# A recommendation tower rewritten: ten tables picked by matmul instead of seven, dot products transposed by VectorE straight from PSUM

## The diff under test

Ten tables are picked (SELECTED) and 16 gathered. For the first pair only six of the ten are picked; the rows of the other four are gathered into early_rows for its two tiles, and those tables are loaded and split while the second pair is being picked. The late gathers of the last pair go. The rows to be gathered form four equal groups of four. ScalarE, not VectorE, copies turned rows out of PSUM (place_rows). The dot products of a tile fill two PSUM banks in two steps of 64 samples, not four of 32; ScalarE no longer evicts them, and VectorE transposes them from PSUM (make_z). Picks alternate between two PSUM banks, turned pairs have a bank of their own, and tables come padded to 128 partitions through three staging buffers that the MLP's weights take over later. The broadcast of indices (ids_b) has one buffer and comes in five pieces of two tables.

The core of the diff:

```diff
-SELECTED = [0, 7, 8, 10, 14, 17, 18]
+SELECTED = [0, 7, 8, 10, 14, 17, 18, 19, 22, 23]
-LATE = SELECTED[5:]
-STAGES = 4
+STAGES = 3
-GROUP_SIZES = [4, 4, 4, 4, 2, 1]
-GRAMS = 4
+NE = 4
+N0 = NS - NE
+EARLY = SELECTED[N0:]
+GROUP = 4
+IDS = 2
+GRAMS = 2
...
 sync
-            def load_ids_b(i):
-                sp.dma_start(ids_b[:, i % 2, :, :], ids_selected[:, bass.ds(i * N, N)]
-                             .rearrange("(a t) n -> a t n", a=1).to_broadcast([CR, NS, N]))\
-                    .then_inc(ids_b_in[i % 2], 16)
+            def load_ids_b(i, k):
+                h = slice(k * IDS, (k + 1) * IDS)
+                sp.dma_start(ids_b[:, h, :], ids_selected[h, i * N:(i + 1) * N]
+                             .rearrange("(a t) n -> a t n", a=1).to_broadcast([P, IDS, N]))\
+                    .then_inc(ids_b_in[k], 16)
...
 gpsimd
+            for t in range(NT):
+                u = t % 2
+                if t < 2:
+                    pool.wait_ge(ids_in[t], 16)
+                    for n in range(NE):
+                        fetch(early_rows[:, u, n, :], t, NF + n, EARLY[n], early_in[u])
+                for g, (a, b) in enumerate(GROUPS):
+                    if t >= 2:
+                        pool.wait_ge(turned, turn_no(t - 2, g) + 1)
+                    for s in range(a, b):
+                        fetch(rows[:, u, s - S0, :], t, s - S0, FETCHED[s - S0], rows_in[u][g])
...
 tensor
+            def gram_blocks(t, c):
+                u = t % 2
+                if c == 0:
+                    pe.wait_ge(turn_taken, turn_no(t, NG - 1) + 1)
+                    pe.wait_ge(staged_taken, t + 1)
+                if t > 0:
+                    pe.wait_ge(z_turned, t)
+                for j in range(GB):
+                    for s in range(QUADS):
+                        p = (c * GB + j) * QUADS + s
+                        m = pe.matmul(gram_ps[s * SUB:s * SUB + F, c, j * F:(j + 1) * F],
+                                      feat[:, u, p, :], feat[:, u, p, :], start=True, stop=True)
+                m.then_inc(grammed, 1)
+            def pick(i, o):
+                k = pick_no(i, o)
+                if i <= 1:
+                    pe.wait_ge(high_done, o + 1)
+                    pe.wait_ge(low_done, o + 1)
+                pe.wait_ge(onehot_done, k + 1)
+                if k >= 2:
+                    pe.wait_ge(pick_taken, k - 1)
+                for c in range(CHUNKS):
+                    for q in range(PARTS):
+                        m = pe.matmul(pick_ps[:, k % 2, 0:N], parts[:, o, q, c * D:(c + 1) * D],
+                                      onehot[:, k % RING, c, :], start=(c == 0 and q == 0),
+                                      stop=(c == CHUNKS - 1 and q == PARTS - 1))
+                m.then_inc(picked, 1)
...
 vector
-            def place_rows(i, u, g, first=False):
-                dve.tensor_copy(feat[:, u, :, a:b],
-                                turn_ps[:, turn_bank(u, g, first), 0:(b - a) * P]
-                                .rearrange("d (s p) -> d p s", p=P)).then_inc(turn_taken, 1)
+            def split_table(o):
+                table = tables_s[o % STAGES]
+                dve.wait_ge(table_in[o], 16)
+                if o > 0:
+                    dve.wait_ge(high_done, o)
+                    dve.wait_ge(low_done, o)
+                dve.tensor_scalar(leading.bitcast(U32), table.bitcast(U32), LEADING, None, ALU.bitwise_and)\
+                    .then_inc(leading_done, 1)
+                dve.wait_ge(leading_done, o + 1)
+                dve.tensor_tensor(parts[:, o, 1, :], table, leading, ALU.subtract).then_inc(low_done, 1)
+            def make_z(t):
+                dve.wait_ge(grammed, GRAMS * (t + 1))
+                blocks = gram_ps[:, :, 0:GB * F].rearrange("p c (j g) -> p g c j", j=GB)
+                if t > 0:
+                    dve.wait_ge(pairs_done, t)
+                dve.transpose(z[:, 0:F, :], blocks)
+                dve.transpose(z[:, F:F + K_MAX, :], blocks[:, 0:K_MAX, :, :]).then_inc(z_turned, 1)
+                dve.wait_ge(z_turned, t + 1)
+                flat = z[:, :, :].rearrange("p g f -> p (g f)")
+                diagonals = bass.AP(flat.tensor, flat.offset + SUB,
+                                    [list(flat.ap[0]), [SUB, K_MAX], [SUB + 1, F]])
+                dve.tensor_copy(pairs[:, t % 2, :, :], diagonals).then_inc(pairs_done, 1)
...
 scalar
-            def keep_grams(i, u, c):
-                t = act.activation(gram[:, u, :, c * GB:(c + 1) * GB],
-                                   gram_ps[:, c % 2, 0:GB * F].rearrange("p (j g) -> p g j", j=GB), ACT.Copy)
+            def keep_pick(i, o):
+                k = pick_no(i, o)
+                act.wait_ge(picked, k + 1)
+                if i > 0 and o == 0:
+                    act.wait_ge(staged_taken, 2 * i)
+                act.activation(staged[:, 1 + o, :], pick_ps[:, k % 2, 0:N], ACT.Copy).then_inc(pick_taken, 1)
+            def place_rows(t, g):
+                a, b = (S0 - NE, S0) if g < 0 else GROUPS[g]
+                k = turn_no(t, g)
+                act.wait_ge(turned, k + 1)
+                act.activation(feat[:, t % 2, :, a:b],
+                               turn_ps[:, k % BANKS, :].rearrange("d (s p) -> d p s", p=P), ACT.Copy)\
+                    .then_inc(turn_taken, 1)
+            def place_staged(t):
+                i, u = t // 2, t % 2
+                slots = 1 + (N0 if i == 0 else NS)
+                act.wait_ge(pick_taken, pick_no(i, slots - 1))
+                act.wait_ge(staged_in, 16 * (i + 1))
+                act.activation(feat[:, u, :, 0:slots],
+                               staged[:, 0:slots, u * P:(u + 1) * P].rearrange("d s p -> d p s"), ACT.Copy)\
+                    .then_inc(staged_taken, 1)
...
```

More of the change, by code:

```diff
@@ L43, with turn_no, pick_no @@
 QUADS = P // SUB
-ROWS = 1000
 CHUNKS = 8
-CR = ROWS // CHUNKS
 PARTS = 2
 LEADING = 0xFFFFF000
-STAGES = 4
+STAGES = 3
 RING = 3
 NS = len(SELECTED)
-NL = len(LATE)
-NE = NS - NL
 NF = len(FETCHED)
 S0 = 1 + NS
-GROUP_SIZES = [4, 4, 4, 4, 2, 1]
-GROUPS = [(S0 + sum(GROUP_SIZES[:g]), S0 + sum(GROUP_SIZES[:g + 1])) for g in range(len(GROUP_SIZES))]
+NE = 4
+N0 = NS - NE
+EARLY = SELECTED[N0:]
+GROUP = 4
+GROUPS = [(S0 + g, S0 + g + GROUP) for g in range(0, NF, GROUP)]
 NG = len(GROUPS)
-assert GROUPS[-1][1] == F
-GRAMS = 4
+assert GROUPS[-1][1] == F and NE == GROUP
+IDS = 2
+BANKS = 2
+GRAMS = 2
 GB = SUB // GRAMS
[L65 to L88, removed]
+def turn_no(t, g):
+    return t * NG + g + min(t + 1, 2)
+def pick_no(i, o):
+    return o if i == 0 else N0 + (i - 1) * NS + o
 def pair_rows():
@@ L160, in tower @@
[L160 to L167, removed]
+        y = sb("y", [P, NT], F32)
+        yt = sb("yt", [NT, P], F32)
+        turn_ps = psum("turn_ps", [P, BANKS, 512])
+        gram_ps = psum("gram_ps", [P, GRAMS, 512])
@@ L174, in tower @@
+        ids_b_in = [sem(f"ids_b_in{k}") for k in range(NS // IDS)]
         staged_in = sem("staged_in")
@@ L284, in _ @@
[L284 to L289, removed]
+            load_ids(1, slice(1, NT))
+            load_ids_b(0, 1)
+            load_table(2)
+            load_ids_b(0, 2)
+            load_table(3)
+            load_dense(0)
+            for o in range(4, NS):
+                load_table(o)
+                if o >= N0 - 1 and o - N0 + 1 < NS // IDS:
+                    k = o - N0 + 1
+                    if k * IDS < N0:
+                        sp.wait_ge(onehot_done, pick_no(0, k * IDS + IDS))
+                    load_ids_b(1, k)
@@ L292, in _ @@
-            load_w2(1)
-            after_rows(1, 0, 3)
             sp.dma_start(w3s[:, :], w3.to_broadcast([P, H2])).then_inc(mlp_in, 16)
             sp.dma_start(b2s[:, :], b2.to_broadcast([P, H2])).then_inc(mlp_in, 16)
[L296 to L302, removed]
+            for i in range(NP):
+                if i + 1 < NP:
+                    sp.wait_ge(staged_taken, 2 * i + 2)
+                    load_dense(i + 1)
+                if i == 0:
+                    sp.wait_ge(turned, turn_no(1, -1) + 1)
+                else:
+                    sp.wait_ge(hidden, i * C1)
+                load_zt(i)
+                if i + 2 < NP:
+                    for k in range(NS // IDS):
+                        sp.wait_ge(onehot_done, pick_no(i + 1, k * IDS + IDS))
+                        load_ids_b(i + 2, k)
@@ L338, in _ @@
[L338 to L342, removed]
         @block.tensor
         def _(pe):
[L346 to L352, removed]
-                    t = pe.transpose(turn_ps[:, bank, (s - a) * P:(s - a + 1) * P],
-                                     rows[:, u, s - S0, :], ident[:, :])
-                t.then_inc(turned, 1)
@@ L357, in gram_blocks, with turn_rows @@
-            def gram_blocks(i, u, c, last=False):
-                if c == 0:
-                    pe.wait_ge(turn_taken, group_turn(i, u, NG - 1) + (BANKS + 1))
-                    pe.wait_ge(staged_taken, i * 2 + (u + 1))
```

(193 more changed lines are left out.)

563 lines of the change are left out of this document (137 added, 426 removed).

## What the kernel has to compute

```python
combined = jnp.concatenate([dense_output[:, None, :], embeddings], axis=1)   # [2048, 27, 128]
interactions = jnp.einsum('bfd,bgd->bfg', combined, combined)
iu, ju = jnp.triu_indices(27, k=1)
z = jnp.concatenate([dense_output, interactions[:, iu, ju]], axis=1)
h = jnp.concatenate([z, r_dense_output], axis=1)                              # 607 wide
h = jnp.maximum(h @ W_top1 + b_top1, 0.0)                                     # 512
h = jnp.maximum(h @ W_top2 + b_top2, 0.0)                                     # 256
y = h @ W_top3
...
```

## The kernel as it stood

| what | value |
|---|---|
| time, median of 3 | 418.22 us (416.21 to 418.38) |
| profiled execution, its own time | 417.03 us, span 415.2 us |
| TensorE matmul busy | 314.9 us (76%), of it 17.65 us in the first 50 us |
| TensorE weight load busy | 277.6 us (67%) |
| VectorE busy | 256.7 us (62%) |
| ScalarE busy | 99.3 us (24%) |
| GpSimd busy | 295.8 us (71%), 308 gathers of rows |
| mean granted TensorE clock | 0.93 |
| DMA | 36.10 MB, mean 87 GB/s |

### Profiler output for the unedited kernel

How to read it: one execution, slowest core, us unless ns; L and a number is a source line. 1 busy time by engine, 2 the same in 40 slices (tenths; PEclk the granted TensorE clock), 3 DMA queues, 4 the chain that set the end, 5 groups by cost and what they waited for, 6 DMA issues and landing times.

```text
span 415.2 us, 13014 instructions
## 1 busy us (share of the span) xinstructions
PE 314.9 (76%) x5733; PEld 277.6 (67%) x5733; DVE 256.7 (62%) x657; ACT 99.3 (24%) x184; POOL 295.8 (71%) x315
## 2 busy tenths in 40 slices
PE   0146568897999894989949896889939697777776
PEld 0046567786898784868838775778838586656576
DVE  3058757985976793578735794478736586344242
ACT  1013315115122411152101411042201521402021
POOL 6777777777777777777777777777777777777500
PEclk9999867998999998799969999699978999969899
DMA  5654455762254226322462216422472222222200
GB/s 114 113 172 156 152 132 142 191 117 80 58 105 102 66 58 122 83 59 66 85 124 53 67 52 113 97 53 65 83 118 61 68 57 67 53 58 53 58 3 1
DMA packets 22140, 36.10 MB, mean 87 GB/s; under 512 B 5714, under 2 KB 15674, under 8 KB 22084
## 3 DMA queue, kind: packets, MB, share of 16 engines
q0 software_dynamic: 9856, 20.20, 24.2%
q1 hardware_dynamic: 12228, 15.06, 12.0%
HBM read 35.24 MB, written 0.01 MB: 85 GB/s over the span
## 4 chain that ended last, share of the span: by engine, by line
POOL 30%; PE 25%; DMA 16%; issue 13%; DVE 11%; SPq 3%; ACT 0%; POOLq 0%; DVEq 0%
POOL rows L318 29%; DMA feat<-tbl 9%; DVE onehot L601 8%; DMA rows<-tbl,idx 7%; PE pick_ps L389 7%; PE gram_ps L369 6%; PE turn_ps L353 4%; PE mlp_ps L402 3%; PE mlp_ps L421 2%; SPq L237 2%; DVE feat L626 2%; PE pick_ps L421 1%; POOL late_rows L318 1%; PE mlp_ps L404 1%; PE turn_ps L379 1%
## 5 line engine op out<-in xcount | busy, mean ns | idle before, releaser
L318 POOL DMA_INDIRECT rows<-tbl,idx x304 | 291.2, 958 | 93.6 <-issue 88.7
L389 PE MATMUL pick_ps<-onehot,parts 125*128 125x256 f32 x864 | 126.5, 303 | 27.1 <-DVE onehot L601 13.6
L601 DVE TENSOR_SCALAR onehot<-ids_b,row_id 125x256 fp32r<-125x256 int32 x432 | 132.8, 379 | 10.7 <-DMA ids_b<-ids_selected 10.7
L389 PEld LDWEIGHTS pick_ps<-onehot,parts 125*128 125x128 f32 x864 | 115.7, 206 | 32.2 <-issue 26.7
L626 DVE COPY feat<-turn_ps 128x512 f32<-128x512 f32 (+1 forms) x90 | 52.1, 590 | 113.5 <-PE turn_ps L353 113.5
L353 PE MATMUL turn_ps<-ident,rows 128*128 128x128 f32 x304 | 54.7, 300 | 51.8 <-DMA rows<-tbl,idx 46.4
L353 PEld LDWEIGHTS turn_ps<-ident,rows 128*128 128x128 f32 x304 | 38.3, 151 | 59.0 <-DMA rows<-tbl,idx 38.4
L369 PEld LDWEIGHTS gram_ps<-feat 128*32 128x32 f32 x4096 | 48.5, 116 | 31.5 <-issue 25.4
L369 PE MATMUL gram_ps<-feat 128*32 128x27 f32 x4096 | 57.0, 201 | 15.8 <-issue 10.5
L770 ACT ACTIVATE gram<-gram_ps 128x216 f32<-128x216 f32 x64 | 22.3, 350 | 107.6 <-PE gram_ps L369 106.2
L793 ACT ACTIVATE staged<-pick_ps 128x256 f32<-128x256 f32 x54 | 20.7, 382 | 102.8 <-PE pick_ps L389 102.8
(11 more groups left out here) (38 smaller groups left out, 114.9 us busy)
## 6 DMA issues: line engine op xcount, KB each, us to landing
ids_b<-ids_selected SPq DMA_DIRECT2D x8, 875.0 KB
rows<-tbl,idx POOLq DMA_INDIRECT x304, 2.8
feat<-tbl SPq DMA_DIRECT2D x7, 500.0 KB
staged<-dense_t SPq DMA_DIRECT2D x8, 128.0 KB
zt<-dense_t SPq DMA_DIRECT2D x8, 128.0 KB, 2.8
w1z<-w_pairs SPq DMA_DIRECT2D x3, 234.0 KB
w1ab<-w_dense SPq DMA_DIRECT2D x2, 256.0 KB
w2s<-w SPq DMA_DIRECT2D x2, 256.0 KB
```

The lines of the kernel that those rows point to most:

```text
L318: pool.indirect_dma_start(to, None, tables[table], bass.IndirectOffsetOnAxis(ap=idx[:, t, n:n + 1], axis=0))\
L389: m = pe.matmul(pick_ps, parts[:, o, q, c * D:(c + 1) * D], onehot[:, o % RING, c, :], start=(c == 0 and q == 0), stop=(c == CHUNKS - 1 an ...
L601: t = dve.tensor_scalar(onehot[:, o % RING, c, :], ids_b[:, i % 2, o, :], row_id[:, c:c + 1], None, ALU.is_equal)
```

## Timing with the edit

Change in run time: +21.0%.

The kernel after takes 504.65 us (502.7 to 508.4), the kernel before 417.37 us beside it: a ratio of 1.210, with a 95% interval of 1.201 to 1.219. The change makes it slower by a fifth; 405 us had been forecast.

A forecast was written before the change was run, and what follows sets the result against it. TensorE was taken to replace GpSimd's gathers as the bound: 342 us busy plus 63 us idle (about 29 at the start, 8 splitting tables, 18 in pairs, 8 in the tail) gave 405 us, range 392 to 422.

The forecast's parts named there:

- The gathers stop being the pace: GpSimd: 264 gathers are left of 308, at 1.25 us each 330 us, so TensorE sets the pace instead.
- 314.9 us become 357 us busy: TensorE's busy time: 352 more pick matmuls add 50 us, 44 fewer row transposes take off 8 us.
- 15 us back from the clock: TensorE: without pauses for gathered rows its clock stays up, which saves 15 us and leaves 342 us busy.
- 3 us idle per pair: TensorE idles 3 us per pair of tiles while ScalarE evicts and places the picks, 18 us in all.
- About 29 us idle at the start and 8 while the last four tables are split: TensorE's idle time at the head: about 29 us, with smaller index load and six tables first; 8 us for later splitting.
- 8 us in the tail: TensorE idles 8 us in the tail, which overlaps fewer matmuls.
- The way in which it could get slower: In-order queues: TensorE loses 7 us per pair to ScalarE, clock keeps dipping, about 430 us; chance of slower 0.17.
- Direct transposition from PSUM buys nothing: VectorE and ScalarE both stay below TensorE, so transposing straight from PSUM alone should gain nothing.

## Looking back

### Why the prediction was wrong

**The main cause.** About half of the slowdown, 44.5 of 87 us, is the number of partitions to which the indices of the picked tables are broadcast: a DMA copies a table's 256 indices of a pair, one row of 1 KB, to every partition. The new kernel pads its tables to 128 partitions and broadcasts to 128; the old one used 125. With 125 partitions from the third pair on, and nothing else changed, the new kernel took 460.1 us instead of 504.7; with 128 the old one took 428.9 us instead of 417.3.

What these loads delay is TensorE's next instructions, which come as DMA packets of 16 KB. In each of five pairs TensorE stood still for 8 to 11 us in the middle of matmuls that wait for nothing; every time such a packet started within 1 us of the end of the load, TensorE went on 1.3 to 1.5 us after it had landed, and the clock stood at 1.2 GHz at the end of the pause and for some us behind it. With 125 partitions these packets went out in the middle of the load, and no pause over 2.6 us was left in the pairs.

Why they are held back is open. To 125 partitions, 5 or fewer of the load's packets were in flight for 85 to 91% of the time, at 46 to 52 ns each (median of a load); to 128, 14 or more were in flight for 11 to 69% of the time, at medians of 60 to 182 ns. The load got hardly faster (1,003 packets in 15.7 us before, 896 in 11.8 us after, 64 against 76 per us). But slow packets alone do not explain the pauses: in the old kernel with 128 partitions the longest, of 9.5 us, came with a median of 46 ns. And that packets slow each other because they read the same 1 KB rows is argued, not shown. The page DMA: Bandwidth & Descriptors of the Trainium skill says in "Why a DMA increments its semaphore by 16 and not by 1" that the number of engines is the largest one up to 16 that divides the slowest dimension of both sides, which is 5 for 125 and 16 for 128; the packets in flight agree. Its advice in "Rules for kernel authors" to use all 16 engines is the opposite of what paid here.

**The other half.** With 125 partitions 43 us of span are left over the kernel before: 13.0 up to the second pair (108.9 against 95.9 us) and 32.0 in the six pairs from the second to the seventh (51.1 us each against 45.8), with 2.0 less in the tail. In the pairs it is the work that ten tables put on TensorE: 43.9 us busy a pair against 38.0 before. With three tables' picks cut to one matmul each, on top of a kernel without the later broadcasts, the time fell from 456.9 to 434.0 us. The idle time did not make up for it: 43.5 us in the six pairs against 46.9 before. Of the 46.9 the waits for gathered rows were 30.5 us; these are gone, but others came. Of the 43.5, 26.6 us in 18 pauses end within 1.6 us after a packet of instructions has landed, against 7.0 us in 9 pauses before; that is read from the trace, and no run took it away. At the head the trace shows a pause of the long kind (7.1 us in the first tile's gram blocks, where the loads still went to 128 partitions in every variant of the new kernel) and VectorE waiting 9.5 us for the weights w_dense, whose load now comes after the last table; neither was taken away in a run, so what each costs is read and not shown.

**Point by point.**

- "The gathers stop being the pace": right. GpSimd waited 101.6 us for TensorE.
- "314.9 us become 357 us busy": 356.1 us were measured, with some luck. The price of a pick was taken at a mean granted clock of 0.93, and at 0.929, with 125 partitions, the busy time was 351.8 us.
- "15 us back from the clock": did not come. The mean granted clock fell from 0.93 to 0.894, because longer pauses took the place of those for rows. With 125 partitions it was 0.929, as high as before and no higher, so even then nothing came back.
- "3 us idle per pair": this is the step that failed. It was 13.6 us a pair (81.8 in six, against 18 forecast), and 7.3 us a pair with 125 partitions, hardly below the 7.8 of the kernel before. The idle time was priced from ScalarE's part in the order of the work alone; the diff also changed a load, from 125 to 128 partitions and from one buffer to five pieces, and the prediction took it only as a smaller first load.
- "About 29 us idle at the start and 8 while the last four tables are split": 52.7 us up to the second pair. "8 us in the tail": 10.2 us.
- The sum of the misses is the error in the span: 14 us busy, 16 at the head, 64 in the pairs, 2 in the tail make 96, and 405 + 96 = 501 us. With 125 partitions it is 10, 16, 25 and 2 us, together 53: without the slow loads the forecast fails too, and the idle time in the pairs is again its largest miss.
- The way in which it could get slower, 7 us of idle time a pair from ScalarE's order, named another cause. Without the later index loads TensorE idled 7.5 us a pair, so idle time of that size was there, but for 33 us of it no releaser is in sight and 10.2 us were for one-hots, against 3.4 us for ScalarE, and it explains neither the 504 us nor the pauses.
- "Direct transposition from PSUM buys nothing": right. Done alone in the old kernel it took 417.7 us, ratio 1.0017 (0.9982 to 1.0052).

Two rivals fell on the way. One is that several broadcasts in flight at once are the harm: issued in three pieces the old kernel's load changed nothing (ratio 1.0026, 0.9998 to 1.0053). The backlog does matter when each load goes to 128 partitions: the new kernel with its five pieces spread out took 470.9 us, but with the narrow broadcast and the backlog left as it was it took 460.1 us. The other is that the new, denser order of the gram blocks makes the long pauses by itself: with a pick between the two groups of a tile they stayed at 7.6 to 9.2 us, and the kernel took 511.9 us.

### What to carry to other kernels

When a diff changes a shape "only" by padding, look at every DMA that takes its shape from it: how many of its packets are in flight, and what has to wait until it ends, can count for more than its bytes. A pause in front of a matmul in the middle of a group without semaphores, at a place that moves by a fixed step from round to round, is late code; look for the packet of instructions just before the pause ends, and for the load at whose end it starts. A DMA share near 1 at few GB/s points to such a load, but the pause can come without it. When one engine stops being the pace, price the next one with the idle time that it shows in the trace (here 7.8 us a pair), and take no clock back before its pauses are known to be gone.

### What the runs showed of the hardware

- Broadcasts of one 1 KB row: 5 or fewer packets in flight for 85 to 91% of a load, at medians of 46 to 52 ns, for 125 partitions; for 128, in the new kernel, 14 or more for 11 to 69%, at medians of 60 to 182 ns. One load ran at 76 against 64 packets per us. In the new kernel the DMA share over such a load was 0.63 to 0.92 with 128 and 0.48 to 0.60 with 125, at 96 to 109 and 105 to 115 GB/s.
- Instructions come in packets of 16 KB on a DMA queue of their own, 0.9 to 2.0 us each, one for about 255 of TensorE's matmuls and weight loads. TensorE goes on about 1.2 to 1.5 us after one that it waited for has landed. Beside a load to 128 partitions the pause was up to 10.7 us; with 125 the longest one inside the six pairs stayed under 2.6 us.
- VectorE's 32x32 transposition of 864 elements took 1,064 ns from PSUM and 1,060 ns from SBUF.
